# Turning the next layer's rows by DMA instead of by TensorE for the first 52 tiles of a graph network's node update

**Profile.** The page is one execution under the profiler, slowest core; times in us unless marked ns, Lnnn a source line. Parts: engine busy times, 40 slices in busy tenths (PEclk is TensorE's granted clock), DMA queues, the critical chain, the costliest instruction groups (busy, mean ns, idle before and its releaser), DMA issues. The chain is left out here.

```text
span 2921.8 us, 45066 instructions
## 1 busy us (share of the span) xinstructions
PE 2454.7 (84%) x13328; PEld 1421.7 (49%) x13328; DVE 1947.3 (67%) x4615; ACT 1529.4 (52%) x2250; POOL 1198.1 (41%) x1984
## 2 busy tenths in 40 slices
PE   0236898889879999899996988979999998799976
PEld 0234555434434445444553545756666665344444
DVE  8854787668667876799874444647888788323344
ACT  8244676445334543355433775648888877232261
POOL 3665775426333332355554531104444444000146
PEclk9998999999999999999997999989999999899975
DMA  5163453368757887766654322223333344101268
GB/s 196 39 244 99 144 160 115 104 157 203 158 114 175 206 183 152 201 219 223 199 184 136 102 79 90 86 84 118 123 116 122 126 147 142 57 0 40 58 223 345
DMA packets 379311, 414.16 MB, mean 142 GB/s; under 512 B 198241, under 2 KB 237574, under 8 KB 376207
## 3 DMA queue, kind: packets, MB, share of 16 engines
q1 hardware_dynamic: 350510, 337.43, 38.6%
q0 software_dynamic: 28640, 74.78, 8.8%
HBM read 172.55 MB, written 198.32 MB: 127 GB/s over the span
## 5 line engine op out<-in xcount | busy, mean ns | idle before, releaser
L218 PE MATMUL s_ps_z<-s_w,slots 128*128 128x512 f16 x2844 | 638.6, 381 | 8.3 <-DMA s_w<-split_self 8.0
L218 PEld LDWEIGHTS s_ps_z<-s_w,slots 128*128 128x128 f16 (+1 forms) x2844 | 279.1, 98 | 324.7 <-issue 9.3
L1614 ACT ACTIVATE s_g<-s_g,s_rn 128x512 f32<-128x512 f32 x237 | 169.8, 716 | 227.0 <-POOL s_rn L1473 227.0
L1473 POOL TENSOR_TENSOR s_rn<-s_em,minus_half 128x1 f32<-128x1 f32 x237 | 178.8, 755 | 219.4 <-DVE s_em L1542 214.3
L1523 DVE SCALAR_TENSOR_TENSOR s_g<-s_ps_z,s_f,s_bias 128x512 f32<-128x512 f32 x237 | 177.8, 750 | 108.0 <-PE s_ps_z L218 94.2
L2543 PE MATMUL z_ps_z<-slots,z_w 128*128 128x512 f16 (+1 forms) x960 | 211.9, 380 | 8.6 <-DMA z_w<-split_root 8.6
L2410 PE MATMUL u_ps_z<-slots,u_w 128*128 (+2 forms) x1920 | 215.9, 273 | 0.0
L2410 PEld LDWEIGHTS u_ps_z<-slots,u_w 128*128 128x128 f16 x1920 | 187.1, 99 | 22.3
L2512 DVE BATCH_NORM_STATS2 z_stats<-slots 128x6 f32<-128x512 f32 (+1 forms) x76 | 52.2, 687 | 186.7 <-ACT slots L2529 186.7
L1533 DVE SCALAR_TENSOR_TENSOR s_junk<-s_g 128x512 f32<-128x512 f32 x237 | 164.5, 694 | 4.4 <-issue 0.3
L218 PE MATMUL s_ps_z<-s_wn,s_aT 128*128 128x512 f16 x720 | 165.2, 379 | 1.8 <-DVE s_aT L1357 1.8
(11 more groups left out here) (393 smaller groups left out, 5690.3 us busy)
## 6 DMA issues: line engine op xcount, KB each, us to landing
h_rows<-s_g SPq DMA_DIRECT2D x237, 256.0 KB, 2.4
x_rows<-q_x SPq DMA_DIRECT2D x79, 256.0 KB, 2.4
s_halves<-x_rows SPq DMA_DIRECT2D x79, 256.0 KB, 2.9
x_rows<-s_halves SPq DMA_DIRECT2D x79, 256.0 KB, 2.1
u_x<-x_rows SPq DMA_DIRECT2D x79, 256.0 KB, 3.0
x_rows<-u_x SPq DMA_DIRECT2D x79, 256.0 KB, 2.1
h_rows<-u_h SPq DMA_DIRECT2D x79, 256.0 KB
f_x<-x_rows SPq DMA_DIRECT2D x79, 256.0 KB, 5.9
```

Source lines behind the costliest of these rows:

```text
L218: ins = nc.tensor.matmul(out_ap, a(c), w[:, part * size + c * n:part * size + (c + 1) * n], start=first and c == 0 and m == 0, stop=stop a ...
L1473: nc.gpsimd.tensor_tensor(out=self.rn[b][:, :], in0=self.em[b][:, :], in1=minus_half[:, :], op=POW).then_inc(self.s_rn, 1)
L1614: nc.scalar.activation(self.g[b][:, :], self.g[b][:, :], ACT.Relu, scale=self.rn[v.buf(2)][:, 0:1]).then_inc(self.s_h, 1)
```

**Starting point.**

| | us |
|---|---|
| median of 3 runs | 2921.13 |
| the profiled execution's own time | 2923.53 |
| its span | 2921.8 |
| TensorE / VectorE / ScalarE / GpSimd busy, whole span | 2454.7 / 1947.3 / 1529.4 / 1198.1 |
| node update, first matmul to last lower half | about 1947 to 2497 |
| load of one tile of x rows in the update (x79), issue to landing | 3.0 |
| upper half on ScalarE from PSUM (L2381), one tile | 0.578 |
| upper half on ScalarE from SBUF in an earlier layer (L1598), one tile | 0.630 |

**Task.**

```python
agg = jax.ops.segment_sum(messages, dst, num_segments=x.shape[0])
u = mish(jnp.concatenate([x, agg], axis=-1) @ W3 + b3)
out = u @ W4 + b4
y = x + out
mu = jnp.mean(y, axis=-1, keepdims=True)
var = jnp.mean(jnp.square(y - mu), axis=-1, keepdims=True)
L2 = (y - mu) * jax.lax.rsqrt(var + LN_EPS) * gamma + beta
...
h = jnp.maximum(_layernorm(x, axis=-1), 0.0)      # rows of this layer (x of L2)
x = x + L2(h, ...)
h = jnp.maximum(_layernorm(x, axis=-1), 0.0)      # rows of the next layer
```

**Modification.** For tiles 0 to 51 the next layer's rows `h4` are no longer turned by TensorE into PSUM. ScalarE and VectorE write the two fp16 halves in row form into a buffer (`rows16`, which is `zg` under another type), and SyncE turns both halves of a tile into `slots` with one DMA transpose. Tiles 52 to 78 stay as they were, and the first two loads into `zg` wait for the last transposes.

```diff
+    PAIR_LOOP_END = 28
...
+    PE_TURNS = 2 * (PAIR_LOOP_END - 2)
+    assert PE_TURNS < FT - 1
+
+    def pe_turns(v):
+        return isinstance(v.t, int) and v.t >= PE_TURNS
...
+            rows16 = [t[:, :].bitcast(F16) for t in zg]
...
-            zg_in = pair("u", "zgin")
+            zg_in, turn_out = pair("u", "zgin"), pair("u", "turnout")
...
                         if e >= 2:
                             sp.wait_ge(s_added, added(v.t - 2))
+                        else:
+                            sp.wait_ge(turn_out[e], 16 * (PE_TURNS // 2))
...
+                def turn(v):
+                    if not pe_turns(v):
+                        b = v.buf(2)
+                        sp.wait_ge(s_lo, v.t + 1)
+                        sp.dma_start_transpose(
+                            slots16[:, bass.ds(v.t * 2 * D, 2 * D)].rearrange("p (c n) -> p c n", n=P),
+                            rows16[b]).then_inc(turn_out[b], 16)
+
                 def step(v):
+                    of_pair(v, 3, turn)
                     of_pair(v, 1, load_x)
...
                 def lo(v):
+                    b = v.buf(2)
                     dve.wait_ge(s_hi, v.t + 1)
-                    nc.vector.scalar_tensor_tensor(out=slot_lo(v.t), in0=ps_t[v.buf(2)][:, :], scalar=SCALE_LN,
-                                                   in1=slot_hi(v.t), op0=MUL, op1=SUB).then_inc(s_lo, 1)
+                    if pe_turns(v):
+                        nc.vector.scalar_tensor_tensor(out=slot_lo(v.t), in0=ps_t[b][:, :], scalar=SCALE_LN,
+                                                       in1=slot_hi(v.t), op0=MUL, op1=SUB).then_inc(s_lo, 1)
+                    else:
+                        nc.vector.scalar_tensor_tensor(out=rows16[b][:, D:2 * D], in0=h4[b][:, :], scalar=SCALE_LN,
+                                                       in1=rows16[b][:, 0:D], op0=MUL, op1=SUB).then_inc(s_lo, 1)
...
                 def next_rows(v):
                     b = v.buf(2)
                     act.wait_ge(norm3.s_ready, v.t + 1)
-                    wait_count(act, s_turn, v.t - 1)
+                    if pe_turns(v.later(-2)):
+                        act.wait_ge(s_turn, v.t - 1 - PE_TURNS)
+                    else:
+                        wait_count(act, s_lo, v.t - 1)
...
                 def hi(v):
-                    act.wait_ge(s_turn, v.t + 1)
-                    nc.scalar.activation(slot_hi(v.t), ps_t[v.buf(2)][:, :], ACT.Copy,
-                                         scale=SCALE_LN).then_inc(s_hi, 1)
+                    b = v.buf(2)
+                    if pe_turns(v):
+                        act.wait_ge(s_turn, v.t + 1 - PE_TURNS)
+                        nc.scalar.activation(slot_hi(v.t), ps_t[b][:, :], ACT.Copy, scale=SCALE_LN).then_inc(s_hi, 1)
+                    else:
+                        act.wait_ge(s_h4, v.t + 1)
+                        wait_count(act, turn_out[b], 16 * v.uses(2))
+                        nc.scalar.activation(rows16[b][:, 0:D], h4[b][:, :], ACT.Copy, scale=SCALE_LN).then_inc(s_hi, 1)
...
                 def turn(v):
-                    pe.wait_ge(s_h4, v.t + 1)
-                    wait_count(pe, s_lo, v.t - 1)
-                    transposes(pe, ps_t[v.buf(2)], h4[v.buf(2)]).then_inc(s_turn, 1)
+                    if pe_turns(v):
+                        pe.wait_ge(s_h4, v.t + 1)
+                        wait_count(pe, s_lo, v.t - 1)
+                        transposes(pe, ps_t[v.buf(2)], h4[v.buf(2)]).then_inc(s_turn, 1)
```

More of the change, by code:

```diff
@@ L2050, in _ @@
                 pipeline(pe, ET, (0, message), (2, project), (1, sums), peel=ET, loop_end=ET)
+    PAIR_LOOP_END = 28
     def by_pairs(eng, step):
-        groups, peel, loop_end = (NT + 1) // 2, 6, 28
+        groups, peel, loop_end = (NT + 1) // 2, 6, PAIR_LOOP_END
         for g in range(peel):
```

**Effect.** New time over old: 1.0053, so slower.

The changed kernel takes 2936.74 us, the median of 9 runs (2931.14 to 2943.25), beside 2921.92 us for the kernel before (10 runs): a ratio of 1.0053, 95% interval 1.0042 to 1.0064, so about 15 us slower, where about 21 us of gain were forecast.

A forecast was written before the change was run, and what follows sets the result against it. TensorE was taken to bound tiles 0 to 51; 0.87 us saved in each of 26 pairs gives 22.6 us, less 1 to 2 us at start and end: about 21 us gained, 2900 us, range 2895 to 2915 us.

The forecast's parts named there:

- The removed work: Node update, tiles 0 to 51: eight fp32 transposes per pair leave TensorE, 0.87 us of the period, 22.6 us for 26 pairs.
- The added engine work: Node update: ScalarE's upper half, read from SBUF, costs 630 instead of 578 ns, 0.1 us a pair; VectorE's lower half hardly changes.
- both stay under the new period: Node update: ScalarE and VectorE, 82.95 and 81.32 us busy of 100 before, stay under the new period of 12.1 us.
- The queue of SyncE: Transposes stand ahead of the coming pair's load; the loop from lower halves through load to residual closes in 11.1 us, under 12.1.
- the addition at its undisturbed duration: In the load's loop, GpSimd's add was taken at 1.25 us a tile.
- Its strongest case for a slower kernel: Transposes hold DMA queues, loads land 3 us later, loop closes at 14 us, 26 pairs lose 1 us each: 2947 us; slower 0.07.

**Why the prediction was wrong.**

**The outcome and its cause.** The changed kernel is 15 us slower (2936.74 against 2921.92 us) because the change closes a loop over ScalarE and VectorE that is longer than TensorE's work. The rows for the next layer lie in two buffers, so ScalarE may write those of tile t only when the engine that works on those of tile t-2 has read them. That was TensorE with its transpose; the change makes it VectorE with the lower fp16 half, which comes late in VectorE's step. ScalarE meets the wait at the head of its queue, ahead of the second sigmoids, the log and the tanh, on which VectorE's products, residual and centring, and with them the following lower half, depend. One turn that I followed takes 13.55 us; the period of a pair rose from 13.03 to 13.68. The same wait put alone into the kernel before, with no transpose moved, gave a period of 13.63 us and 2932.96 us against 2922.01.

**The removed work: right.** The prediction took 0.87 us a pair off TensorE and expected a period near 12.1 us (its 12.96 us for the period before come from a count of matmuls; the starts of the products give 13.03). With the next rows moved behind the log on ScalarE and the loads ahead of the transposes on SyncE, the period is 12.16 us, 0.87 under 13.03, and the time 2897.83 us: 24 us under the kernel before, where 22.6 were reckoned. TensorE did bound the stretch, and the saving was real; it was not reached.

**The added engine work: its size right.** The upper half from SBUF took 613 ns (630 reckoned, 578 before), the lower half 682 instead of 680.

**The step that failed: the wait of the next rows.** The prediction said of ScalarE and VectorE that "both stay under the new period". That was true of their busy time and beside the point: their busy time was compared with the period, and of the waits that tie the engines only one loop was followed, that of the load. The wait of ScalarE's next rows on the lower half got no term in the sum. It cost 0.60 us a pair when it was put alone into the kernel before (13.63 against 13.03 us), and in the changed kernel it also hid the 0.87 us that TensorE saved. The diff has it in the open: in `next_rows` the wait on the transposes is replaced by one on the lower half. The trace of before could have shown that it is late: the two lower halves start at 2158.54 and take 1.28 us together, so the first ends near 2159.2, while ScalarE's next rows started at 2158.51:

```profile
2158.51 0.81 ACT L747 ACTIVATE u_h<-u_x,u_n_sh,u_n_rs 128x512 f32<-128x512 f32 x1 [0.76 <-POOL u_n_sh L742]
```

The new wait ends 0.7 us after the point where the old schedule began the rows, in a schedule that was to become 0.87 us shorter, and most of ScalarE's chain stands behind it.

**The queue of SyncE: loop seen, one term missing.** The prediction followed lower half, two transpose issues, load, addition, residual, and found 11.1 us, under the new period. The issues (1.24 us) and landings (3.2) came out as taken, and in the changed kernel this loop limits next to nothing: with the loads ahead of the transposes the period went from 13.68 to 13.63 us. But it is not free. With only the next rows moved behind the log and the loads still late, the period was 13.10 instead of 12.16 us, because the late load puts GpSimd's addition on top of VectorE's lower half of u: 1.64 us each instead of 0.75 for that operation, 1.54 instead of 1.27 for the addition. That adds 1.8 us a pair to VectorE, and the residual stands right behind it. The prediction had taken the addition at its undisturbed duration. Its strongest case for a slower kernel was this load, landing 3 us late because the transposes hold the DMA queues; the loads landed after 2.9 us (3.0 before), and the slowdown came from the wait of the next rows.

**What is shown and what is argued.** That the wait is enough to cause the slower period, and that with the next rows behind the log and early loads the whole saving appears, are results of runs. That GpSimd's addition and VectorE's lower half of u slow each other is read from traces where they overlap and where they don't; no run varied this alone. Of the 6 us by which the loads ahead improved the changed kernel (2930.69 against 2936.74 us), 2.6 are found in the update, and the rest stays open.

**What to carry to other kernels.**

When an operation moves to another engine, look first at who is now the last reader of each buffer and which wait of the writer changed with it; with two buffers, follow that wait through the whole queue of the engine that meets it and back to the releaser, and compare that loop with the period, not the engines' busy time. A wait at the head of an engine's queue delays all that stands behind it. The cure here was cheap: to move the waiting operation back behind work that doesn't need it, one line for ScalarE (next rows behind the log) and one for SyncE (transposes behind the loads). And when a load becomes late, ask what its consumer will then overlap with.

**What the runs showed of the hardware.**

VectorE and GpSimd can slow each other strongly on plain fp32 arithmetic. VectorE's lower half of u (two SBUF inputs, 128x512) took 0.75 us where GpSimd's addition of two SBUF tiles was over as it began (next rows behind the log, loads ahead of the transposes) and 1.64 on average where the addition fell on it (next rows behind the log, loads late), and the addition went from 1.27 to 1.54. VectorE's products, which read one input from PSUM, did not suffer: before the change they ran beside the same addition (GpSimd from 2151.68 to 2154.18, VectorE's four products from 2151.88 to 2153.54) at their usual 0.48 us each. The Trainium skill, page "SBUF — State Buffer", section "Who interferes with whom", says that a VectorE instruction with two SBUF inputs contends with a GpSimd instruction that reads SBUF, and one with at most one SBUF input, outside its two-port modes, does not; the traces agree on both: 0.75 against 1.64 us with two SBUF inputs, 0.48 beside the addition with one. A DMA transpose of one tile of 128 rows by 1,024 halves (256 KB) took 1.24 us of SyncE's queue and 3.2 us to land, also between ordinary loads and stores, and the share of the 16 DMA engines that was busy rose from 0.36 to 0.55 (2050 to 2150 us), and to 0.62 with the next rows behind the log and the loads ahead of the transposes; there no engine waited for a DMA between 2050 and 2280 us.
